# Routed top-8 picks in an order sorted on the chip, added at an address held in a register

## What was changed

The key of each pick (its level, with additions that put the latest pick of each tile into the last eight places in the order of tiles 7 to 0) is ranked against the 63 others, and a 0/1 matrix of ranks moves the slots, the levels and the tile numbers into sorted order with two matmuls. GpSimd issues the picks in that order. VectorE no longer knows at build time which tile a pick belongs to: for the first 56 it loads the tile's offset into a register and adds at that address, one add after the other; the last 8 are in fixed order. The slot and level computation that stood ahead of the loop is spread over its first turns, and the loads of w2 and the second down no longer wait for the levels. The tiles it works on move to a part of `big`.

```diff
-        key = part(area, 5760, 512).rearrange("p (t e) -> p t e", t=NT)
-        probs = g2[:, 0:512].rearrange("p (t e) -> p t e", t=NT)
-        rest = g2[:, 512:1024].rearrange("p (t e) -> p t e", t=NT)
-        mask = ctxT[:, 0:256].bitcast(BF16).rearrange("p (t e) -> p t e", t=NT)
+        key = part(big, 12288, 512).rearrange("p (t e) -> p t e", t=NT)
+        probs = part(big, 12800, 512).rearrange("p (t e) -> p t e", t=NT)
+        rest = part(big, 13312, 512).rearrange("p (t e) -> p t e", t=NT)
+        mask = part(big, 13824, 256, BF16).rearrange("p (t e) -> p t e", t=NT)
...
+        SORTED = NT * (K - 1)
+        FIRST_SORT = 6
+        add_row, sub_row = part(big, 14080, NT * K), part(big, 14144, NT * K)[0:1, :]
+        below, moves = part(big, 14208, NT * K)[0:NT * K, :], part(big, 14272, NT * K)[0:NT * K, :]
+        slot_f, slotT = part(big, 14336, NT * K), part(big, 14400, P)[0:NT * K, :]
+        key_col, rank_col = t8[7][0:NT * K, 0:1], t8[7][0:NT * K, 1:2]
+        row_a, row_b = (part(big, 14528 + 64 * i, NT * K)[0:1, :] for i in range(2))
+        off_row = small[0:1, 684:748].bitcast(I32)
...
         picks = [w13[:, E * WB - (q + 1) * DM:E * WB - q * DM] for q in range(NT * K)]
-        pick_order = sorted(((t, k) for t in range(NT) for k in range(K)), key=lambda tk: (2 * tk[1] - tk[0], tk[1]))
+        last_picks = range(NT - 1, -1, -1)
+        accs = bank(0, 4)
...
-            sp.wait_ge(s["lev_row"], 1)
+            sp.wait_ge(s["seg_rows"], 2)
...
             pool.wait_ge(s["x3"], NT)
+            st.add(pool.iota(add_row, [[1, NT * K]], base=NT * K, channel_multiplier=0, allow_small_or_imprecise_dtypes=True))
+            st.add(pool.memset(sub_row, 0.0))
+            st.wait()
+            st.add(pool.iota(add_row.rearrange("p (t k) -> p t k", t=NT)[:, :, 0:1], [[8 - 8192, NT], [0, 1]], base=NT * K + 32768 + 8192 * (NT - 1), channel_multiplier=0, allow_small_or_imprecise_dtypes=True))
+            st.add(pool.iota(sub_row[0:1, SORTED:NT * K], [[8192, NT]], base=32768, channel_multiplier=0, allow_small_or_imprecise_dtypes=True))
             st.add(pool.iota(pos_at, [[P, TK]], base=0, channel_multiplier=1, allow_small_or_imprecise_dtypes=True))
             st.wait()
...
-            for q, (t, k) in enumerate(pick_order):
-                n = t * K + K - 1 - k
-                level = pool.value_load(lev_row[0:1, n:n + 1], min_val=1, max_val=LAST_PAIR + 1)
+            dead = E
+            for q in range(NT * K):
+                level = pool.value_load(lev_row[0:1, q:q + 1], min_val=1, max_val=LAST_PAIR + 1)
                 pool.wait_ge(s["landed"], level)
                 pool.sem_inc(s["pool_chain"], 1)
                 lowest = (E * WB - (q + 1) * DM) // WB
-                pool.wait_ge(s["m_h"], TK + E - lowest)
-                if k >= 1:
-                    pool.wait_ge(picked[t], 16 * k)
-                pool.indirect_dma_start(picks[q], None, y_dram, bass.IndirectOffsetOnAxis(ap=slot[:, n:n + 1], axis=0)).then_inc(picked[t], 16)
+                if lowest < dead:
+                    pool.wait_ge(s["m_h"], TK + E - lowest)
+                    dead = lowest
+                if q >= NT:
+                    pool.wait_ge(picked[q % NT], 16 * (q // NT))
+                pool.indirect_dma_start(picks[q], None, y_dram, bass.IndirectOffsetOnAxis(ap=slot[:, q:q + 1], axis=0)).then_inc(picked[q % NT], 16)
...
-            st.link(v.tensor_scalar(tile_base, tile_first, float(P), None, ALU.mult))
-            st.link(v.tensor_tensor(tile_last, tile_base, base, ALU.is_lt))
-            st.link(v.scalar_tensor_tensor(out=limit, in0=tile_base, scalar=float(P), in1=tile_last, op0=ALU.add, op1=ALU.mult))
-            st.link(v.tensor_tensor(shift, numbers, tile_base, ALU.subtract))
...
-            st.link(v.tensor_tensor(probs, key, each(limit), ALU.is_le))
-            st.link(v.tensor_tensor(probs, probs, each(shift), ALU.mult))
-            st.link(v.tensor_tensor(probs, probs, mask, ALU.mult))
-            st.link(v.tensor_tensor(key, key, probs, ALU.add))
-            sorted_places()
-            st.link(v.tensor_scalar(s0, slot8, -1.0, None, ALU.add))
-            st.add(v.tensor_scalar(slot8, s0, 2.0, float(LAST_PAIR * 2 * P), ALU.mult, ALU.add))
-            st.link(v.tensor_scalar(tile_first, s0, 1.0 / P, -FLOOR, ALU.mult, ALU.add))
-            st.link(v.tensor_scalar(tile_first, tile_first, ROUND, -ROUND, ALU.add, ALU.add))
-            st.link(v.tensor_scalar(tile_last, tile_first, 0.5, -0.25, ALU.mult, ALU.add))
-            st.link(v.tensor_scalar(tile_last, tile_last, ROUND, -ROUND, ALU.add, ALU.add))
-            v.tensor_scalar(s0, tile_last, 1.0, None, ALU.add).then_inc(s["lev"], 1)
-            st.link(v.scalar_tensor_tensor(out=slot8, in0=tile_first, scalar=-255.0, in1=slot8, op0=ALU.mult, op1=ALU.add))
-            st.link(v.scalar_tensor_tensor(out=slot, in0=tile_last, scalar=-258.0, in1=slot8, op0=ALU.mult, op1=ALU.add))
-            v.wait_ge(s["lev_ps"], 1)
-            v.tensor_reduce(t8[7][0:NT * K, 0:1], ps[0:NT * K, 7, 2 * P:3 * P], AX, ALU.max).then_inc(s["lev"], 1)
-            v.wait_ge(s["lev_ps"], 2)
-            v.tensor_copy(lev_row, ps[0:1, 7, 3 * P:3 * P + NT * K]).then_inc(s["lev_row"], 1)
...
+            def in_second_phase():
+                st.link(v.tensor_tensor(probs, key, each(limit), ALU.is_le))
+                st.link(v.tensor_tensor(probs, probs, each(shift), ALU.mult))
+
+            def of_chosen(_):
+                st.link(v.tensor_tensor(probs, probs, mask, ALU.mult))
+
+            def shifted(_):
+                st.link(v.tensor_tensor(key, key, probs, ALU.add))
+
+            def sorted_half(g):
+                for t in range(NT // 2 * g, NT // 2 * (g + 1)):
+                    st.add(v.max(out=slot8[:, K * t:K * t + K], in_=key[:, t, :]))
+                st.wait()
+
+            def places(_):
+                st.link(v.tensor_scalar(s0, slot8, -1.0, None, ALU.add))
+                st.add(v.tensor_scalar(slot8, s0, 2.0, float(LAST_PAIR * 2 * P), ALU.mult, ALU.add))
+                st.link(v.tensor_scalar(tile_first, s0, 1.0 / P, -FLOOR, ALU.mult, ALU.add))
+                st.link(v.tensor_scalar(tile_first, tile_first, ROUND, -ROUND, ALU.add, ALU.add))
+
+            def levels(_):
+                st.link(v.tensor_scalar(tile_last, tile_first, 0.5, -0.25, ALU.mult, ALU.add))
+                st.link(v.tensor_scalar(tile_last, tile_last, ROUND, -ROUND, ALU.add, ALU.add))
+                v.scalar_tensor_tensor(out=s0, in0=tile_last, scalar=float(NT * K), in1=add_row, op0=ALU.mult, op1=ALU.add).then_inc(s["lev"], 1)
+
+            def rows_of_y(_):
+                st.link(v.scalar_tensor_tensor(out=slot8, in0=tile_first, scalar=-255.0, in1=slot8, op0=ALU.mult, op1=ALU.add))
+                v.scalar_tensor_tensor(out=slot_f, in0=tile_last, scalar=-258.0, in1=slot8, op0=ALU.mult, op1=ALU.add).then_inc(s["lev"], 1)
+
+            def latest(_):
+                v.wait_ge(s["lev_ps"], 1)
+                v.tensor_reduce(key_col, ps[0:NT * K, 4 + FIRST_SORT % 2, 2 * P:3 * P], AX, ALU.max).then_inc(s["lev"], 1)
+
+            def ranked(_):
+                v.wait_ge(s["lev"], 3)
+                v.wait_ge(s["lev_ps"], 2)
+                st.add(v.scalar_tensor_tensor(out=below, in0=ps[0:NT * K, 4 + FIRST_SORT % 2, 2 * P:2 * P + NT * K], scalar=key_col, in1=onesb[0:NT * K, 0:NT * K],
+                                              op0=ALU.is_lt, op1=ALU.mult, accum_out=rank_col))
+                st.link(v.tensor_copy(slotT, ps[0:NT * K, 4 + FIRST_SORT % 2, 3 * P:4 * P]))
+                v.tensor_scalar(moves, iota[0:NT * K, 0:NT * K], rank_col, None, ALU.is_equal).then_inc(s["lev"], 1)
+
+            def slots_moved(_):
+                v.wait_ge(s["lev_ps"], 3)
+                st.add(v.tensor_copy(slot, ps[:, 4 + FIRST_SORT % 2, 2 * P:2 * P + NT * K]))
+                st.link(v.tensor_tensor(row_a, ps[0:1, 4 + FIRST_SORT % 2, 3 * P:3 * P + NT * K], sub_row, ALU.subtract))
+                v.sem_inc(s["lev"], 1)
+
+            def rows_moved(_):
+                E64 = 0.5 - 0.5 / (NT * K)
+                st.add(v.tensor_scalar(row_b, row_a, 1.0 / (NT * K), -E64, ALU.mult, ALU.add))
+                st.link(v.tensor_scalar(row_a, row_a, 1.0 / K, -(0.5 - 0.5 / K), ALU.mult, ALU.add))
+                st.add(v.tensor_scalar(row_b, row_b, ROUND, -ROUND, ALU.add, ALU.add))
+                st.link(v.tensor_scalar(row_a, row_a, ROUND, -ROUND, ALU.add, ALU.add))
+                st.add(v.scalar_tensor_tensor(out=row_a, in0=row_b, scalar=-float(K), in1=row_a, op0=ALU.mult, op1=ALU.add))
+                v.tensor_copy(lev_row, row_b).then_inc(s["lev_row"], 1)
+                st.wait()
+                st.link(v.tensor_scalar(off_row, row_a, float(DM), None, ALU.mult))
+
+            segment_ends()
+            in_second_phase()
...
```

(72 more changed lines are left out.)

## What the kernel has to compute

```
router_logits = x @ w_gate
probs = softmax(router_logits)
topk_w, topk_idx = top_k(probs, 8)
topk_w = topk_w / sum(topk_w)
h = x @ w13[e]; gate, up = h[..., :96], h[..., 96:]
y[e] = (silu(gate) * up) @ w2[e]
out = sum over the 8 picks of topk_w * y[e]
x = x + out
```

## Baseline

| what | value |
|---|---|
| median of 3 runs | 510.4 us (509.14 to 510.41) |
| the profiled execution, its own time | 512.02 us |
| its span | 510.3 us |
| TensorE busy | 353.2 us (69%) |
| VectorE busy | 384.6 us (75%) |
| GpSimd busy | 257.8 us (51%) |
| 64 gathers ahead of gate-up (L425) | 61.3 us busy, 958 ns each |
| 64 picks (L438) | 60.5 us busy, 945 ns each |
| granted TensorE clock, mean | 0.838 |

### Profiler output for the unedited kernel

The page is one execution under the profiler, slowest core; times in us unless marked ns, Lnnn a source line. Parts: engine busy times, 40 slices in busy tenths (PEclk is TensorE's granted clock), DMA queues, the critical chain, the costliest instruction groups (busy, mean ns, idle before and its releaser), DMA issues.

```text
span 510.3 us, 8241 instructions
## 1 busy us (share of the span) xinstructions
PE 353.2 (69%) x1731; PEld 246.2 (48%) x1734; DVE 384.6 (75%) x1022; ACT 270.7 (53%) x641; POOL 257.8 (51%) x237
## 2 busy tenths in 40 slices
PE   5556587777777336559833199999999999997000
PEld 3223132322333113337722188888898899886000
DVE  3789798999999879889679755666665676667932
ACT  3759766664765158672309355666566555544000
POOL 6240889996997115330000577666622304564773
PEclk9878599998999865767755589999999999999555
DMA  8998999000000010000290279889876768788344
GB/s 234 314 326 289 383 388 387 4 1 1 0 1 0 1 42 0 1 0 1 78 314 21 66 217 279 264 273 277 258 224 191 243 208 268 241 266 258 94 128 119
DMA packets 62880, 84.98 MB, mean 167 GB/s; under 512 B 7578, under 2 KB 42098, under 8 KB 62834
## 3 DMA queue, kind: packets, MB, share of 16 engines
q1 hardware_dynamic: 56370, 65.57, 39.0%
q0 software_dynamic: 6464, 18.91, 13.4%
HBM read 48.67 MB, written 35.78 MB: 165 GB/s over the span
## 4 chain that ended last, share of the span: by engine, by line
PE 47%; DVE 22%; ACT 9%; issue 8%; DMA 6%; POOL 4%; POOLq 2%; SPq 1%; ACTq 0%; DVEq 0%
PE ps L1361 15%; PE ps L1379 10%; PE ps L1169 6%; DVE big L556 4%; PE ps L1342 3%; DMA g<-in_L_ffn_w_dram 3%; PE ps L1370 3%; POOLq L431 2%; DMA wgate<-in_L_ffn_w_gate_dram 2%; DVE big L568 2%; ACT area L1041 2%; POOL big L393 2%; DVE big L477 2%; PE ps L1157 2%; PE ps L1275 1%
## 5 line engine op out<-in xcount | busy, mean ns | idle before, releaser
L425 POOL DMA_INDIRECT area<-y_dram,g x64 | 61.3, 958 | 67.6 <-DVE g L789 39.3
L438 POOL DMA_INDIRECT w<-y_dram,g x64 | 60.5, 945 | 68.9 <-PE ps L1361 39.2
L393 POOL TENSOR_TENSOR big<-w,big 128x1024 f32<-128x1024 f32 x32 | 75.2, 2351 | 26.0 <-DVE big L522 21.3
L556 DVE TENSOR_TENSOR_SCAN big<-ps,big 128x1024 f32<-128x1024 f32 x32 | 72.9, 2279 | 4.1 <-ACT ps L937 2.8
L1169 PE MATMUL ps<-big,ident 128*128 128x512 f32 x128 | 65.4, 624 | 2.6 <-POOL big L380 1.8
L1379 PE MATMUL ps<-g,area 96*128 96x256 f32 x202 | 61.6, 386 | 1.6 <-DMA g<-in_L_ffn_w_dram 1.5
L1361 PE MATMUL ps<-w,big 128*128 x256 | 52.9, 330 | 0.0
L1361 PE MATMUL ps<-w,area 128*128 128x192 f32 x252 | 51.7, 327 | 0.4 <-ACT area L1062 0.3
L839 DVE SCALAR_TENSOR_TENSOR area<-ps,big,area 128x96 f32<-128x96 f32 x64 | 20.3, 318 | 38.3 <-ACT area L1068 34.3
L1068 ACT ACTIVATE area<-ps 128x96 f32<-128x96 f32 x127 | 31.7, 250 | 29.6 <-PE ps L1361 29.1
L1361 PEld LDWEIGHTS ps<-w,area 128*128 128x128 f32 x252 | 43.8, 189 | 5.0 <-ACT area L1062 1.9
(11 more groups left out here) (258 smaller groups left out, 753.4 us busy)
## 6 DMA issues: line engine op xcount, KB each, us to landing
y_dram<-w SPq DMA_DIRECT2D x2, 8192.0 KB, 34.7
y_dram<-area SPq DMA_DIRECT2D x64, 256.0 KB, 3.4
w<-in_L_ffn_w_dram SPq DMA_DIRECT2D x16, 768.0 KB, 9.5
g<-in_L_ffn_w_dram SPq DMA_DIRECT2D x101, 96.0 KB
ctxT<-in_L_ffn_w_dram SPq DMA_DIRECT2D x26, 96.0 KB
area<-in_L_ffn_w_dram SPq DMA_DIRECT2D x2, 1024.0 KB, 10.6
xt<-in_x_dram SPq DMA_DIRECT2D x1, 1024.0 KB, 5.9
y_dram<-area SPq DMA_DIRECT2D x1, 1024.0 KB, 5.5
```

Source lines behind the costliest of these rows:

```text
L393: pool.tensor_tensor(pair(lb[2 + m % 2]), bsb[m % 2].unsqueeze(1).broadcast_to([P, NH, 512]), du[:, :, 512 * c:512 * c + 512], ALU.mult).t ...
L425: pool.indirect_dma_start(g_buf[j % GATHERS], None, rows, bass.IndirectOffsetOnAxis(ap=idx[:, j:j + 1], axis=0)).then_inc(gathered[j % GAT ...
L438: pool.indirect_dma_start(picks[q], None, y_dram, bass.IndirectOffsetOnAxis(ap=slot[:, n:n + 1], axis=0)).then_inc(picked[t], 16)
L556: v.tensor_tensor_scan(lb[4 + m % 2], bank(2 * (m % 2), 2), lb[2 + m % 2], 0.0, ALU.mult, ALU.add).then_inc(s["scan"], 1)
```

## A guess before measuring

VectorE's chain of adds was taken to bound the kernel: first add at 467 us, 56 adds at 0.8 us to 512, eight last adds 2.6 us, then 3.7 us to the span's end, giving 518 us, range 502 to 526.

## On the chip

Change in run time: +4.3%.

The changed kernel takes 533.9 us (median of 4 runs, 530.18 to 539.26) against 510.03 us before (4 runs, 509.14 to 510.41), so 24 us slower. The ratio on record, which leaves out the run of 539.26 us because it fell in a slower state that any kernel shows now and then, is 1.043, 95% interval 1.037 to 1.049. The profiled execution took 533.32 us, its span is 531.6 us. Before, span and time of the profiled execution were 510.3 and 512.02 us.

A forecast was written before the change was run, and what follows sets the result against it.

The forecast's parts named there:

- That VectorE, not GpSimd, would set the end: End of the kernel: GpSimd's picks alone would give about 496 us, VectorE's adds bind instead at 518 us.
- What the chain does: VectorE's adds: formerly overlapping at 0.33 us each, now 56 in one chain with a register load and address between two.
- The size of one step: VectorE, one add to the next: about 0.42 + 0.38 = 0.8 us, so 56 adds take 45 us.
- The start of the adds: Loop and VectorE's first add come 3 us earlier, at 467 instead of 470 us, as levels move into the loop.
- The sum: VectorE's end: adds from 467 to 512, eight last adds 2.6 us, 3.7 us to the span's end, 518 us.
- The gain of the sorting: GpSimd's picks at the end: about 17 stay behind instead of 26, so issue ends near 490 us.
- The other side: VectorE's loads cost under 0.2 us apiece, adds keep close to GpSimd, about 500 us; faster by over 0.3%: chance 0.27.
- break-even: VectorE's chain of adds: an add every 0.66 us would leave the kernel's time unchanged.

## Afterwards

### Why the prediction had the right direction and too small a size

The prediction was 518 us, 8 more than before, because the adds on VectorE would end last; the kernel took 533.9 us, 24 more. The main cause of the slowdown: the first 56 adds of picks became one chain with a register load and an address between every two, 0.99 us from add to add. They took 55.3 us, and VectorE finished 35 us after GpSimd had issued its last pick. With the same adds at fixed addresses and no load, they took 26.09 us and the kernel 503.3 us instead of 533.9.

- **That VectorE, not GpSimd, would set the end: right.** The prediction held that the adds would bind at the end instead of the picks. GpSimd issued its last pick at 492.87 us, 10.3 us earlier than before (503.16), and the last add ended only at 528.3 us.
- **What the chain does: right in kind.** It was not the loss of overlap by itself. Static adds in one chain, in the old order, took 510.0 us, as the kernel before. It was what stood inside the chain. The kernel used two registers in turn, which looks like a prefetch, but the wait for the add before stood ahead of the next load, so nothing overlapped. With the load and the snap moved behind the issue of the add, and the work unchanged, the time fell from 533.9 to 514.3 us.
- **The size of one step: this is the term that failed.** For the time from one add to the next the prediction took 0.42 us for the add and 0.38 us for what stands between, from GpSimd's and ScalarE's idle time of about 0.3 us beside a register load. Measured: 0.43 us and 0.56 us. The 0.56 us are 0.03 after the add, 0.30 for the load, 0.04 for the snap, 0.05 for the address, and three gaps of 0.04 to 0.05 between these. The idle times of the other engines were only what stuck out from under their own work: in the kernel before, GpSimd's load of a level ran from 497.55 to 497.84 us, and the issue of the pick before it lasted until 497.85. ScalarE's load at 410.31 to 410.59 us ran nearly all of its time under a silu that ended at 410.56. In the chain of adds nothing covers the load. The 56 adds took 55.3 us where the prediction had 44.8: 10.5 us.
- **The start of the adds: the second term that failed.** The prediction had the loop and with it the first add 3 us earlier, at 467 us. The first add came at 470.27 us. The first turn on TensorE did start 4.85 us earlier, but the first four turns were then paced by the gathers, the first gate-up came 2.7 us earlier, and the loop ended 1.2 us earlier, 0.9 of which had arisen ahead of the change. The same was seen in four more profiles with the early start: the loop ended 184.6 to 187.5 us after the step ahead of the change, 185.3 in the changed kernel and 185.7 before. What takes the gain back inside the loop was not tried and stays open. The first add then stood behind 1.27 us of idle time, mostly the first two register loads, that the fixed addresses do not have. Together 3.3 us.
- **The sum.** 518 forecast, plus 10.5, plus 3.3, gives 531.8; the span is 531.6. The forecast was in fact a sum over the span, and the time is 1.7 us above it.
- **The gain of the sorting: about right, and hidden.** The prediction had 26 picks left after the last wait for a store before and 17 after the sorting, and the last issue near 490 us. There were 25 and 18, and the last issue came at 492.87 us. That is 24.3 us after the end of TensorE's loop, against 33.4 before. The prediction also laid a stop of 13.31 us ahead of the tenth pick to a result not yet stored, although the profile's row names a gate-up matmul as what ended it. It was right: in the changed kernel the tenth pick waits for the same weights and was issued at 400.62 us instead of 420.19. Sorted order with fixed addresses, adds still in one chain, took 503.3 us against 510.0 in the old order: 6.7 us that sorting gives where the adds pay nothing for addresses.
- **The other side.** Loads under 0.2 us, for 500 us in all, were the condition for a faster kernel, and an add every 0.66 us was to be break-even. The load alone takes 0.30 us. With it under the add the step is 0.61 us, yet the kernel took 514.3 us, 0.6% slower than the 510.8 us timed beside it. The break-even had counted on adds starting at 467 us, and they started at 471.10. It was also worked out in the span, and the time is 1.8 us above it.

### What to carry to other kernels

Before a short operation is given a run-time address in a dependent chain, write down the whole train of sequencer steps from one operation to the next, gaps included, and multiply it by the count; here it was larger than the add itself. Registers in turn are a prefetch only if the load also stands ahead of the wait in program order. The gain of a run-time order has to be set against what its consumer pays for addresses: here 6.7 us in the kernel's time against 30.6. And the next limit stands close behind: of the 9 us by which sorting brought the picks forward, the chain of adds hid some 1.7 us (an estimate) even at fixed addresses.

### What the runs showed of the hardware

- A register load from on-chip memory by VectorE's sequencer takes 0.30 us (median 302 ns, the longest 695). It runs under an add that was issued before it, if no wait for that add stands between them: with the load moved there the cadence fell from 0.99 to 0.61 us.
- The snap takes 0.04 us and the address 0.05 us, and the gaps of 0.03 to 0.05 us around these steps, in which the profile shows nothing, come to 0.17 us an add, more than half the load.
- An add at a register's address takes as long as one at a fixed address: 433 against 432 ns for 128 x 256 in PSUM.
